# Slot lists that hold one number for eight tokens, in a transformer of two mixture-of-experts layers

## The diff under test

Each expert's list holds one number for eight tokens instead of one for each. TensorE makes it: the mask is the stationary operand, and the moving one has 16 columns of powers of two, so that a group's eight mask bits become one number below 256. VectorE adds 256 times the group's rank where that number isn't zero, takes the 64 largest of 256 groups, takes these apart into 8 x 64 candidates, and takes the 64 largest of the 512. The last pass over 128 numbers stays. GpSimd's product in the gate stage is gone, the mask has two buffers, and `tokv` (128 x 32) gives way to `bitv` (128 x 16) and `groupv` (128 x 264).

```diff
@@ project_and_gate: GpSimd
-                s.do(pool.tensor_tensor(keyrow[:], mask[:], bc(tokv[:, of_chunk(c)]), ALU.mult))
@@ ScalarE
-                a.activation(keys[i * E0:(i + 1) * E0, (c // 2) * CH * P:(c // 2 + 1) * CH * P], ps[7][0:E0, :],
-                             ACT.Copy).then_inc(keys_in, 1)
+                a.activation(keys[i * E0:(i + 1) * E0, (c // 2) * CH * GPT:(c // 2 + 1) * CH * GPT],
+                             ps[7][0:E0, 0:CH * GPT], ACT.Copy).then_inc(keys_in, 1)
@@ TensorE
             def turn_keys(c):
-                e.wait_ge(pool_own, (c + 1) * POOL_CHUNK)
+                e.wait_ge(own, FIRST + c * DVE_STEPS + 6 + 2 * CH)
...
                 for k in range(CH):
-                    last = e.transpose(ps[7][0:E0, k * P:(k + 1) * P], keyrow[:, k, :], t["ident"][:])
+                    last = e.matmul(ps[7][0:E0, k * GPT:(k + 1) * GPT], mask[:, c % 2, k, :], bitv[:],
+                                    start=True, stop=True)
@@ pick_slots: VectorE
             def largest(out, a, b):
 
                 for r in range(CAP // 8):
-                    s.do(dve.max(out[:, r * 8:(r + 1) * 8], a[:]))
+                    s.do(dve.max(out[:, r * 8:(r + 1) * 8], a))
                     if r < CAP // 8 - 1:
-                        s.do(dve.match_replace(b[:], out[:, r * 8:(r + 1) * 8], a[:], 0.0))
+                        s.do(dve.match_replace(b, out[:, r * 8:(r + 1) * 8], a, 0.0))
                     a, b = b, a
-            largest(first, keys, work)
+            of_group = groupv[:, 0:HALF_GROUPS]
+            s.do(dve.scalar_tensor_tensor(out=work[:, 0:HALF_GROUPS], in0=keys[:], scalar=0.0, in1=of_group,
+                                          op0=ALU.is_gt, op1=ALU.mult))
+            s.do(dve.tensor_tensor(keys[:], keys[:], work[:, 0:HALF_GROUPS], ALU.add))
+            largest(groups, keys[:], work[:, 0:HALF_GROUPS])
+            lot = float(2 ** BITS)
+            s.do(dve.tensor_scalar(high[:], groups[:], 0.5 - lot / 2, SPACED, ALU.add, ALU.add))
+            s.do(dve.tensor_scalar(high[:], high[:], -SPACED, None, ALU.add))
+            s.do(dve.tensor_tensor(low[:], groups[:], high[:], ALU.subtract))
+            s.done(dve.tensor_scalar(high[:], high[:], BITS / lot, None, ALU.mult))
+            for j in reversed(range(BITS)):
+                s.do(dve.tensor_scalar(held[:, :, j], low[:], float(2 ** j), None, ALU.is_ge))
+                if j:
+                    s.do(dve.scalar_tensor_tensor(out=low[:], in0=held[:, :, j], scalar=-float(2 ** j), in1=low[:],
+                                                  op0=ALU.mult, op1=ALU.add))
+            s.do(dve.tensor_tensor(candidates[:], high[:].unsqueeze(2).broadcast_to([P, CAP, BITS]),
+                                   groupv[:, HALF_GROUPS:].unsqueeze(1).broadcast_to([P, CAP, BITS]), ALU.subtract))
+            s.do(dve.tensor_tensor(candidates[:], candidates[:], held[:], ALU.mult))
+            largest(first, candidates[:].rearrange("p g j -> p (g j)"), work[:])
             s.done(dve.tensor_copy(both[:, 0:CAP], first[0:E0, :]))
             s.do(dve.tensor_copy(both[:, CAP:2 * CAP], first[E0:P, :]))
-            largest(found, both, both2)
+            largest(found, both[:], both2[:])
```

More of the change, by code:

```diff
@@ L793 @@
 N_TOK = B * S
+BITS = 8
+GPT = P // BITS
+HALF_GROUPS = N_TOK // BITS // 2
+SPACED = 1.5 * 2.0 ** (23 + BITS)
 def chunks(eng, body):
@@ L835, in gate_weights @@
 def gate_weights(t, sb, sem):
-    shapes = {"gw": [P, E0], "gb": [P, E0], "ws1": [P, SI], "ws3": [P, SI], "ws2": [I0, 2, D], "tokv": [P, NT],
+    shapes = {"gw": [P, E0], "gb": [P, E0], "ws1": [P, SI], "ws3": [P, SI], "ws2": [I0, 2, D], "bitv": [P, GPT], "groupv": [P, HALF_GROUPS + BITS],
               "wo": [P, D], "bo": [P, D]}
@@ L841, in gate_weights @@
                       (w["gw"][:], t["gate_wT"]), (w["ws1"][:], t["ws1T"]), (w["ws3"][:], t["ws3T"]),
-                      (w["ws2"][:], t["ws2T"]), (w["tokv"][:], t["tokv"]),
+                      (w["ws2"][:], t["ws2T"]), (w["bitv"][:], t["bitv"]), (w["groupv"][:], t["groupv"]),
                       (w["gb"][:], t["gate_b0"].partition_broadcast(P))]
@@ L853, in sb @@
             return ctx.enter_context(nc.sbuf_tensor(name, shape, dt))
-        gw, gb, ws1, ws3, ws2, tokv, wo, bo, loaded = (t["w4"][n] for n in (
-            "gw", "gb", "ws1", "ws3", "ws2", "tokv", "wo", "bo", "loaded"))
+        gw, gb, ws1, ws3, ws2, bitv, wo, bo, loaded = (t["w4"][n] for n in (
+            "gw", "gb", "ws1", "ws3", "ws2", "bitv", "wo", "bo", "loaded"))
         LOADED = 16 * len(t["w4"]["transfers"])
@@ L864, in project_and_gate @@
         sc = sb("gsc", [P, CH, E0])
-        sel, rep, mask = sb("sel", [P, CH, E0]), sb("rep", [P, CH, E0]), sb("mask", [P, CH, E0])
+        sel, rep, mask = sb("sel", [P, CH, E0]), sb("rep", [P, CH, E0]), sb("mask", [P, 2, CH, E0])
         top = sb("top", [P, CH, 8])
-        keyrow = sb("keyrow", [P, CH, E0])
         zero = sb("gzero", [P, E0])
@@ L880, in project_and_gate @@
         rows = t["rows"].rearrange("(c k p) r -> c p k r", k=CH, p=P)
-        DVE_STEPS, POOL_CHUNK, STAT_STEPS = 6 + 3 * CH, 3, CH + 2
+        DVE_STEPS, POOL_CHUNK, STAT_STEPS = 6 + 3 * CH, 2, CH + 2
         FIRST = 1
@@ L1141, in masks @@
                 s.settle()
-                if c:
-                    dve.wait_ge(pool_own, c * POOL_CHUNK)
+                if c >= 2:
+                    dve.wait_ge(kt, c - 1)
                     stand_alone(dve)
-                s.done(dve.tensor_tensor(mask[:], rep[:], sel[:], ALU.not_equal))
+                s.done(dve.tensor_tensor(mask[:, c % 2, :, :], rep[:], sel[:], ALU.not_equal))
             def ranks(c):
@@ L1150, in ranks @@
                 for k in range(CH):
-                    s.done(dve.tensor_tensor_scan(xrow[:, c % XR, k, D + E0:ROW], mask[:, k, :], zero[:],
+                    s.done(dve.tensor_tensor_scan(xrow[:, c % XR, k, D + E0:ROW], mask[:, c % 2, k, :], zero[:],
                                                   0.0, ALU.add, ALU.add))
@@ L1197, in sb @@
             return ctx.enter_context(nc.sbuf_tensor(name, shape, dt))
-        half = N_TOK // 2
-        work = sb("work", [P, half])
+        work = sb("work", [P, CAP * BITS])
+        groups, high, low = (sb(n, [P, CAP]) for n in ("groupsk", "highk", "lowk"))
+        candidates, held = (sb(n, [P, CAP, BITS]) for n in ("candidatesk", "heldk"))
+        groupv = t["w4"]["groupv"]
         first = sb("firstk", [P, CAP])
@@ L2753, in network @@
         t["w4"] = gate_weights(t, sb, sem)
-        t["keys"] = sb("keys", [P, N_TOK // 2])
+        t["keys"] = sb("keys", [P, HALF_GROUPS])
         with ExitStack() as c:
@@ L2807, in constants @@
         "fills": np.broadcast_to(P * np.arange(NT), (P, NT)).astype(np.float32),
-        "tokv": (N_TOK - P * np.arange(NT)[None] - part[:, None]).astype(np.float32),
+        "bitv": ((part[:, None] // BITS == np.arange(GPT)[None]) * 2.0 ** (part[:, None] % BITS)).astype(np.float32),
+        "groupv": np.concatenate([2.0 ** BITS * (N_TOK // BITS - (2 * (np.arange(HALF_GROUPS)[None] // (CH * GPT))
+                                                                  + part[:, None] // E0) * CH * GPT
+                                                 - np.arange(HALF_GROUPS)[None] % (CH * GPT)),
+                                  np.tile(np.arange(BITS)[None], (P, 1))], 1).astype(np.float32),
     }
```

## The computation

```python
E, K, CAP = 64, 6, 64
scores = jax.nn.softmax(xf @ gate_w.T, axis=-1)
_, idx = jax.lax.top_k(scores + gate_b, K)
flat_e = idx.reshape(-1)
order = jnp.argsort(flat_e)                 # by expert, then by token
se = flat_e[order]
pos = jnp.arange(T * K) - starts[se]        # the token's place in its expert's list
tok = order // K
xb = jnp.zeros((E, CAP, D)).at[se, pos].set(xf[tok], mode='drop')
```

## Baseline

| what | value |
|---|---|
| median of 3 runs | 1378.34 us (1375.77 to 1385.26) |
| the profiled execution's own time | 1376.43 us |
| its span in the profile | 1374.5 us |
| busy: TensorE, VectorE, ScalarE, GpSimd | 1199.5, 1078.1, 807.5, 368.2 us |
| TensorE's granted clock, mean | 0.917 of full speed |

### Profiler output for the unedited kernel

One profiled execution on the slowest core, in us unless ns is written; L12 is line 12 of the kernel. 1 busy time (PEld: TensorE's weight loads), 2 busy tenths in 40 slices (PEclk: granted clock), 3 DMA queues, 4 the chain that ended last, 5 costly groups with the idle time before them and its releaser, 6 DMA issues. The chain is left out here.

```text
span 1374.5 us, 26648 instructions
## 1 busy us (share of the span) xinstructions
PE 1199.5 (87%) x9243; PEld 682.5 (50%) x9243; DVE 1078.1 (78%) x2802; ACT 807.5 (59%) x1122; POOL 368.2 (27%) x380
## 2 busy tenths in 40 slices
PE   6899999999999999999997887377488699789993
PEld 4544444444444444444443654166256477677772
DVE  5599999999999999999981797745269555667675
ACT  4438878878878878888886452111077443245551
POOL 5410000000000000000001331177476225767652
PEclk9869999999999999999998897656699899899997
DMA  5714512212202212201110014386630000223244
GB/s 182 288 70 162 193 47 90 90 60 90 90 32 90 90 60 90 90 33 59 60 60 1 31 62 150 86 153 156 242 127 1 0 1 32 61 70 87 74 132 136
DMA packets 76973, 124.74 MB, mean 91 GB/s; under 512 B 14132, under 2 KB 48290, under 8 KB 76779
## 3 DMA queue, kind: packets, MB, share of 16 engines
q1 hardware_dynamic: 69739, 110.02, 23.6%
q0 software_dynamic: 7104, 13.02, 4.1%
HBM read 61.20 MB, written 66.29 MB: 93 GB/s over the span
## 5 line engine op out<-in xcount | busy, mean ns | idle before, releaser
L774 DVE TENSOR_REDUCE mx<-psum 128x1 f32<-128x512 f32 x1024 | 619.5, 679 | 13.5 <-PE psum L649 10.4
L731 ACT ACTIVATE probs<-psum 128x1024 f32<-128x1024 f32 x512 | 520.2, 1026 | 152.2 <-PE psum L661 151.9
L649 PE MATMUL psum<-akT,aqT 32*128 32x512 f32 x1024 | 379.8, 510 | 10.3 <-DVE mx L774 2.2
L680 PE MATMUL psum<-probs,vaug 128*32 128x256 f32 x4096 | 321.3, 392 | 0.2
L661 PE MATMUL psum<-aqT,akT 32*128 32x512 f32 x1024 | 257.1, 495 | 0.1
L649 PEld LDWEIGHTS psum<-akT,aqT 32*128 32x128 f32 x1024 | 180.3, 187 | 61.8 <-DVE mx L774 48.5
L661 PEld LDWEIGHTS psum<-aqT,akT 32*128 32x128 f32 x1024 | 96.1, 182 | 198.3 <-issue 165.0
L680 PEld LDWEIGHTS psum<-probs,vaug 128*32 128x32 f32 x4096 | 84.3, 108 | 121.1 <-ACT probs L731 67.6
L413 POOL TENSOR_TENSOR vaug<-vrows,bv_sb 128x256 f32<-128x256 f32 x16 | 11.5, 727 | 494.5 <-PE psum L680 494.5
L2139 POOL DMA_INDIRECT pair_rows<-yo,dest x78 | 77.5, 994 | 46.4 <-DVE dest L2637 31.4
L2130 POOL DMA_INDIRECT slot_rows<-slotrows,slot x64 | 62.1, 970 | 30.2 <-issue 15.8
(11 more groups left out here) (314 smaller groups left out, 1787.5 us busy)
## 6 DMA issues: line engine op xcount, KB each, us to landing
slot_rows<-pads SPq DMA_DIRECT2D x32, 585.0 KB
pick_rows<-zeros SPq DMA_DIRECT2D x48, 256.0 KB
yk<-pick_rows SPq DMA_DIRECT2D x8, 1536.0 KB, 8.7
aqT<-query_operands SPq DMA_DIRECT2D x16, 512.0 KB, 3.7
akT<-key_operands SPq DMA_DIRECT2D x16, 512.0 KB, 4.6
xg<-slot_rows SPq DMA_DIRECT2D x78, 65.0 KB
query_operands<-qhi SPq DMA_DIRECT2D x8, 512.0 KB
key_operands<-khi SPq DMA_DIRECT2D x8, 512.0 KB
```

Of the source, the lines that this page charges most:

```text
L649: last = e.matmul(bank[:], qT[g][r, i * P:(i + 1) * P], kT[g][r, c * 512:(c + 1) * 512], start=True, stop=True)
L680: last = e.matmul(ctxp[h * R:(h + 1) * R, q], vaug[g][:, kt, h, :], probs[:, (2 * k + h // 2) % SLOTS, h % 2, q], start=(kt == 0 and part ...
L731: a.activation(probs[:, n % SLOTS, :, :], scores[:, n % 2, :, :], ACT.Exp)\
L774: dve.reduce_max(mx[:, h, i, c:c + 1], bank[:], X_AXIS).then_inc(tp_free, 1)
```

## Expected

It took VectorE alone to bound the stretch from gate stage to first gather: 25.2 us of new instructions for 35.35, 10 us less, nothing counted for the gate stage. Likeliest 1368 us, range 1361 to 1376.

## Measured

About level: a run takes 0.46% less time than it did.

The kernel after the change takes 1372.4 us (median of 20 runs, 1369.7 to 1380.28), the kernel before 1378.11 us (median of 20, 1375.77 to 1388.46). The ratio is 0.9954 with a 95% interval of 0.9937 to 0.9971: 4 to 9 us faster, inside the stated range, but little more than half of the 10 us that were summed up.

A forecast was written before the change was run, and what follows sets the result against it.

The forecast's parts named there:

- the 10 us that were summed up: Slot picking behind the gate stage: new instructions sum to 25.2 us for the old pass's 35.35, 10 us less.
- VectorE alone sets the end of the picking, so what it saves moves everything up: Between gate stage and first row gather: VectorE never rests, SyncE ends over ten microseconds earlier, so all 10 us count.
- price by width, plus a fixed pause: VectorE's picking: 1.05 ns an element plus 0.07 us between instructions; passes 7.3 and 11.3 us, 19 narrow instructions 4.2.
- TensorE waits for VectorE behind the key product, so the chunk's length stays; I count nothing: Gate stage: key product maybe a few tenths longer per chunk, absorbed by TensorE's 1.39 us wait for VectorE; counted as nothing.
- The feared counter-case: 23 added picking instructions near 0.7 us each eat the 10 us; key product's fractions add 3 over eight chunks: 1381 us.

## Review

### Why the prediction was right about the picking and wrong about the gate stage

**The main cause.** Two opposite terms make the measured 6 us. The shorter slot picking gives 9.27 us, all on the path (43.87 us from the end of the gate stage to the first gather before, 34.60 after). The gate stage ahead of it, in which TensorE's key product got thinner, gives 2 to 4.6 us back (99.79 us before; 104.35 and 101.75 in two executions after), because TensorE's granted clock fell to its lower level three times in its steady part instead of once. The table has one profiled execution for each kernel: the time of the three chunks in which such spells occur, each from one mask of VectorE to the next, the last part from the last mask to the stage's end, and the whole stage, in us.

| kernel and key product of a chunk | three chunks | last part | stage |
|---|---|---|---|
| before: 4 transposes of 128 columns | 30.54 | 7.79 | 99.79 |
| before, with 8 passes of 16 | 32.15 | 6.05 | 99.46 |
| before, with 8 passes of 128 | 28.91 | 6.05 | 96.37 |
| changed: 8 passes of 16 | 34.98 | 7.64 | 104.35 |
| changed, 16, picking as long as before | 34.28 | 6.88 | 101.75 |
| changed, with 8 passes of 64 | 30.51 | 7.78 | 99.64 |
| changed, with 8 passes of 128 | 28.99 | 6.05 | 97.00 |

In both kernels the three chunks take longest with 16 columns and least with 8 passes of 128. With nothing changed but its moving operand padded with zeros from 16 to 128 columns, and the same 64 numbers copied out, no spell was left there, and the kernel took 1364.61 us for 1372.4.

**The step "VectorE alone sets the end of the picking, so what it saves moves everything up" held.** SyncE's last issue came 5 us ahead of the gather also after the change, and the part behind the first gather took 486.42 us before and 487.13 after, 486.56 and 486.03 in two runs whose picking was as short, and 488.78 in one with the longer picking back. That scatters by some 2 us, and shows no loss from the shorter picking.

**The step "price by width, plus a fixed pause" held, with one term too small.** The passes over 256 and 512 numbers came to 7.34 and 11.35 us for 7.3 and 11.3 forecast. The 19 instructions of 64 elements took 5.01 us for 4.2: 0.264 each with the pause, not the 0.22 taken from a 64-wide copy. The whole is 9.27 us for 10. The Trainium skill, page "VectorE: DVE Perf Modes", section "The TRN2 errata — SBUF-src ops pay a fixed extra latency per instruction", gives (N + 151)/0.96 ns for an addition of two float32 tensors, checked there at N of 512 and 2048; by it an estimate for 64 elements is 0.224 us and for 512 is 0.691. The trace agrees: 0.226 us for the 64-wide subtraction and 0.693 for the 512-wide one.

**The step "TensorE waits for VectorE behind the key product, so the chunk's length stays; I count nothing" failed.** Its first half was true: the product took 0.64 us for 0.60 and a wait of 1.26 us still stood behind it. What it left out is that TensorE's clock isn't a constant of the stage; the profile before showed that already, with 0.87 of full clock over the stage and one spell in it. In a spell of the changed kernel the same products took 2.95 us for 2.02, 1.81 for 1.00 and 4.87 for 3.62, and VectorE, for which TensorE waits in an undisturbed chunk, came to wait for TensorE: 10.5 us over the stage for the gate product, 5.8 before. So a term put at nothing was worth 3.7 to 4.4 us in the three chunks. The stated range, 1361 to 1376 us, held the time because it was wide, not because this was foreseen. With the moving operand at 64 columns, as many as the old transposes had, the stage took 99.64 us and the waits 5.8, the values of before. The Trainium skill, page "TensorE: Matmul & The Clock Gate", Part 1, section "What's actually happening", describes the lower clock as the default state, which activity releases. The profile agrees in the two levels, 0.50 and 1.00 of full clock, and in that the low one had fewer spells in the kernels with a wider key product.

**The feared counter-case was the wrong one.** It was 23 added instructions at 0.7 us each, and a key product that holds TensorE up by its length, for 3 us more. Of the 23, 19 took 0.264 us each, two 0.46 and two 0.73. With 128 columns the product is longer, 8.7 us in all for 5.1, and the stage is the shortest of the changed kernel's.

**What stays open.** The thin product put alone into the old kernel lengthened the three chunks by 1.61 us, with one spell more, and the stage not at all (99.46 us), as its last part ran at full clock and was 1.74 us shorter. In the changed kernel the chunks grew by 3.74 and 4.44 us. What else of the change helps to bring the other spell, GpSimd's product gone or ScalarE's shorter copy, wasn't tried by itself; with 64 columns, all of that cost nothing (30.51 us for 30.54). What sets off a spell, and why the last part runs at full clock in one kernel and not in another, isn't shown. Each stage length is from one profiled execution, and the attention ahead of it scattered by 9 us over seven of them, so a single profile can't carry a difference of some microseconds in the whole time.

### What to carry to other kernels

Where TensorE shares a loop with a slower engine and its clock moves between two levels, taking work from it can cost time even where it waits: read the granted clock stretch by stretch before and after, and compare the duration of an unchanged product (3.62 or 4.87 us here) rather than busy shares. A few columns of zeros in an operand that is being loaded anyway may be worth more than the time they take; here 112 of them took the kernel from 1372.4 to 1364.61 us (from 0.9954 to 0.9887 of the time before the change). And cut two traces at events that both have before believing that equal spans mean equal kernels.

### What the runs showed of the hardware

- A product that did more work made its stage faster: in the unchanged rest of the old kernel, 8 passes of 128 columns in place of 4 transposes shortened the gate stage from 99.79 to 96.37 us, and the time by 0.24% (0.07 to 0.41). Half of that, 1.71 us, is one spell of low clock that went; the other half, in the stage's last part, isn't shown to come from the product's width.
- The spells of low clock stand at nearly the same distances from the start of the stage in two executions of the same gate code (about 30, 55 and 85 us), at 0.50 to 0.87 of full clock in 5 us stretches in which TensorE is counted busy for 3.4 to 5.0 us. Before one of them it had waited only 1.26 us, and another shows first in a product that it didn't wait for; the same wait of 1.26 us also stood without a fall behind it.
- Maxima of eight cost 0.286, 0.428, 0.695 and 2.295 us at 128, 256, 512 and 2048 numbers: 1.05 ns for each, and 0.15 us besides.
